# Interleaving the router's logits with the first expert products over the last attention block

## The edit

The order of the items of `DL15` and the slots that they take are changed. Before, the items fill the slots from the front: 9 logits; 7 logits and 2 M tiles; 6 M tiles; none. After, every third slot is left empty, and each chunk takes six items: 6 logits; M, 2 logits, M, 2 logits; the same again; M, 2 logits, 3 M. An M tile is the first item of chunks 2, 3 and 4. DVE's wait for the block before moves along with the first M tile.

```diff
-DL15 = ([("glog", tt) for tt in range(NTO)]
-        + [("mmq", 0, 0, 0), ("mmq", 0, 0, 1), ("mmq", 0, 1, 0),
-           ("mmq", 0, 1, 1), ("mmq", 1, 0, 0), ("mmq", 1, 0, 1),
-           ("mmq", 1, 1, 0), ("mmq", 1, 1, 1)])
+_GL = [("glog", tt) for tt in range(NTO)]
+_MM = [("mmq", 0, 0, 0), ("mmq", 0, 0, 1), ("mmq", 0, 1, 0),
+       ("mmq", 0, 1, 1), ("mmq", 1, 0, 0), ("mmq", 1, 0, 1),
+       ("mmq", 1, 1, 0), ("mmq", 1, 1, 1)]
+DL15 = (_GL[0:6] + [_MM[0], _GL[6], _GL[7], _MM[1], _GL[8], _GL[9],
+                    _MM[2], _GL[10], _GL[11], _MM[3], _GL[12], _GL[13],
+                    _MM[4], _GL[14], _GL[15]] + _MM[5:8])
...
+_DEAL_GS = [gs for gs in range(36) if gs % 3 != 2]
...
 def _dl15_qc(qc):
-    return list(range(9 * qc, min(9 * qc + 9, len(DL15))))
+    return [_DEAL_GS.index(gs) for gs in range(9 * qc, 9 * qc + 9)
+            if gs % 3 != 2]
...
                         elif pj == 15 and dealt < 9 and k % 3 == 1:
-                            di = 9 * qc + dealt
-                            if di < len(DL15):
-                                pe_deal15(di)
-                                dealt += 1
+                            gs = 9 * qc + dealt
+                            dealt += 1
+                            if gs % 3 != 2:
+                                pe_deal15(_DEAL_GS.index(gs))
...
-                if i == NTO:
+                if (Q, ic, jc) == (0, 0, 0):
                     W(dv, ("av", 14, 3, 31))
```

## The program it belongs to

```python
xn = layernorm(x)
# attention: 16 "heads" of 64 columns over the reshaped projections
Q = (xn @ Wq.T).reshape(H, b, s, 64)        # K, V alike
out = softmax(Q K^T) V                      # no scale
y = out + xn
attn = (y - mean(y)) / sqrt(var(y) + eps)   # over all rows and columns of a batch
# experts
logits = xn @ w_gate.T                      # 8 experts, top 2, softmax gates
ffn = sum_e gates[:, e] * ((xn @ w_in[e].T) @ w_out[e].T)
result = x + attn + ffn
```

## The kernel as it stood

| | us |
|---|---|
| time, two runs | 5578.12 and 5882.02 |
| the profiled execution, time | 5577.84 |
| the profiled execution, span of the slowest core | 5576.1 |
| PE busy in the span | 4678.4 (84%) |
| ACT busy in the span | 2384.1 (43%) |
| DVE busy in the span | 1393.9 (25%) |
| last attention block, first logits item to last output copy | 3810.4 to 4071.1 |

### Profiler output for the unedited kernel

The page is one execution under the profiler, slowest core; times in us unless marked ns, Lnnn a source line. Parts: engine busy times, 40 slices in busy tenths (PEclk is TensorE's granted clock), DMA queues, the critical chain, the costliest instruction groups (busy, mean ns, idle before and its releaser), DMA issues.

```text
span 5576.1 us, 63165 instructions; the slowest of 8 cores (5556.3 to 5576.1 us)
## 1 busy us (share of the span) xinstructions
PE 4678.4 (84%) x19689; PEld 1794.5 (32%) x19844; DVE 1393.9 (25%) x3704; ACT 2384.1 (43%) x2275; POOL 146.3 (3%) x290
## 2 busy tenths in 40 slices
PE   3688888888888985888888888889849999999994
PEld 2333333332332113333233333332214444444441
DVE  3311211112112014121211211111033334444445
ACT  1466666666666541666666666665510000000000
POOL 1000000000000000000000000000000000000000
PEclk8898989999898556999898999996769999999997
DMA  4100000000000001000000000003007755557743
GB/s 67 18 1 5 5 1 5 1 5 5 1 5 4 1 4 28 4 5 1 5 5 1 5 1 5 5 1 61 1 8 113 121 90 91 88 94 121 115 70 87
DMA packets 86065, 173.97 MB, mean 31 GB/s; under 512 B 4864, under 2 KB 4864, under 8 KB 85760
## 3 DMA queue, kind: packets, MB, share of 16 engines
q0 software_dynamic: 83456, 161.54, 18.4%
q1 hardware_dynamic: 2304, 8.39, 0.4%
HBM read 323.06 MB, written 8.39 MB: 59 GB/s over the span
## 4 chain that ended last, share of the span: by engine, by line
PE 67%; ACT 15%; issue 5%; DVE 5%; DMA 4%; DVEq 2%; ACTq 0%; POOL 0%; POOLq 0%
PE P_S L477 17%; PE P_OT L383 15%; ACT AR L313 14%; PE P_S L542 13%; PE P_B L357 5%; PE P_A L357 5%; PE P_OT L560 4%; DMA AR<-woutT 3%; PE P_B L560 2%; PE P_A L560 2%; DMA xstg<-xb 1%; DVEq L686 1%; DVE gsc L687 1%; ACT AR L323 1%; PE P_B L366 1%
## 5 line engine op out<-in xcount | busy, mean ns | idle before, releaser
L313 ACT ACTIVATE AR<-P_S,consts 128x1024 bf16<-128x1024 f32 x2048 | 2255.7, 1113 | 1327.4 <-PE P_S L477 1323.1
L383 PE MATMUL P_OT<-AR 128*65 128x512 bf16 x4096 | 1369.5, 419 | 236.0 <-ACT AR L313 235.5
L477 PE MATMUL P_S<-AR 64*128 64x512 bf16 x4096 | 1385.9, 426 | 4.4 <-DVE xnTb L648 1.6
L542 PE MATMUL P_S<-AR 128*128 128x512 bf16 x3951 | 876.3, 382 | 83.2 <-DVE AR L802 57.5
L383 PEld LDWEIGHTS P_OT<-AR 128*65 128x65 bf16 x4096 | 350.8, 116 | 1026.6 <-issue 1008.4
L542 PEld LDWEIGHTS P_S<-AR 128*128 128x128 bf16 x4032 | 395.4, 98 | 562.6 <-issue 94.1
L477 PEld LDWEIGHTS P_S<-AR 64*128 64x128 bf16 x4096 | 243.9, 97 | 948.0 <-issue 942.0
L804 DVE TENSOR_TENSOR AR<-P_S,AR 128x512 bf16<-128x512 f32 x380 | 262.8, 692 | 418.9 <-PE P_S L542 418.9
L576 DVE CAST AR<-P_A 64x256 bf16<-64x256 f32 x256 | 106.5, 416 | 900.0 <-PE P_A L357 900.0
L576 DVE CAST AR<-P_B 64x256 bf16<-64x256 f32 x256 | 106.5, 416 | 893.6 <-PE P_B L357 893.6
L357 PE MATMUL P_B<-xnTb,AR 128*65 128x256 bf16 x2048 | 322.0, 309 | 0.0
(11 more groups left out here) (107 smaller groups left out, 1687.2 us busy)
## 6 DMA issues: line engine op xcount, KB each, us to landing
AR<-winN POOLq DMA_DIRECT2D x64, 1024.0 KB, 15.5
AR<-woutT POOLq DMA_DIRECT2D x64, 1024.0 KB, 24.7
xstg<-xb POOLq DMA_DIRECT2D x80, 256.0 KB, 4.7
out<-AR SPq DMA_DIRECT2D x16, 512.0 KB, 2.9
AR<-wqT POOLq DMA_DIRECT2D x2, 1024.0 KB, 14.0
AR<-wkT POOLq DMA_DIRECT2D x2, 1024.0 KB, 25.5
AR<-wvT POOLq DMA_DIRECT2D x2, 1024.0 KB, 36.1
identsb<-idin POOLq DMA_DIRECT2D x1, 32.0 KB, 2.1
```

The costliest lines, as they stand in the source:

```text
L313: inst = ac.activation(AR[:, R_PT + sl * 1024: R_PT + (sl + 1) * 1024], stb[:, 0:1024], AF.Exp, bias=consts[:, 0:1])
L383: last = pe.matmul(pOT[0:65, hq * 512:(hq + 1) * 512], lhs, rhs, start=(k == 0), stop=(k == 31))
L477: last = pe.matmul(stb[0:128, hq * 512:(hq + 1) * 512], lhs, rhs, start=True, stop=True)
L542: last = pe.matmul(BK[bk][:, 0:512], lhs, rhs, start=(kt == 0), stop=(kt == 7))
```

## A guess before measuring

The last attention block's chunks were taken to pace with TensorE's clock, on the path to the expert stage; savings of 10, 3, 9 and 1.3 us gave 23, up to 30, and 5578 us was forecast to become 5553, range 5530 to 5590.

## Measured

Faster: a run takes 0.57% less time than it did.

The changed kernel takes 5540.88 us where the kernel before takes 5578.22 us (medians of all executions). The ratio of the undisturbed ones is 0.9943, with a 95% interval of 0.9925 to 0.9961: faster by 0.6%, or 32 us (21 to 42). A program on all eight cores has some executions in which a die runs at a lower clock; they are in the medians and are left out of every ratio here.

What follows compares the result with a forecast made beforehand.

Steps and rivals of the forecast that it cites:

- The change removes no work, and the time should fall by the clock alone: Last projection block of attention: an M item at the second step of chunks 2, 3 and 4 should bring near full clock.
- The clock stays up between M tiles: Last attention block: attention steps alone still held the clock at 1.00, with 7.6 exponentials in 10 us.
- The prediction's rival: Clock falls to half between M items: chunk 3 takes 72 us, chunks 2 and 4 lose 8 to 10; 5612 us, within 2%.
- a sum of 23 us (up to 30): Four attention chunks: 10, 3, 9 and 1.3 us less in chunks 2, 3, 4 and 1; 30 with cheaper M items.
- put at 1.0 us: Cost of each logit item in chunk 2 after, an estimate; about 0.45 us was read in chunk 1 at half clock.
- put at 2.3 us: Most that an M item costs, from chunk 3 before: 56 us less 32 steps of 1.32 us, over six items.
- the chunk's slow start: Start of a chunk before its clock rises: 2 us added to the sums of chunks 2 and 4 after.
- the three chunks after: Chunks 2, 3 and 4 of the changed kernel, forecast at 53, 53 and 55 us.
- a step of attention: One exponential's step in the last attention block at clock 1.00, put at 1.32 us; 2.0 us at 0.50.
- Chunks 2 and 4 before: Kernel before, last attention block: 63 us for chunk 2 and 64 us for chunk 4, forecast to fall by 10 and 9.
- 1.3 us was forecast for three logit items fewer: Chunk 1 of the last attention block, at clock 0.50: loses three logit items, 1.3 us less.

## Review

### Why the prediction was right, and where its sum was off

The forecast was 5553 us, and 5540.88 us was measured, where the kernel before takes 5578.22 us. All chunk times here run from one output copy to the next, and so hold about 6 us of transposes.

**The main cause.** A chunk of attention (32 steps: scores, one exponential, output matmuls) in which TensorE is granted 0.50 (1.2 GHz) takes about 70 us, and one with the clock lifted at its second step takes about 51. One M tile (eight packed matmuls, 128 rows by 128 columns of weights, 512 moving columns) lifts it, and the attention steps then hold it until PE's pause in the transposes at the chunk's end. The kernel before had its first M tile at step 22 of chunk 2 and none in chunk 4; the change puts one at the second step of chunks 2, 3 and 4. Those chunks went from 69.3, 57.8 and 69.7 us to 53.0, 51.9 and 55.8. The clock's gain is in chunks 2 and 4. Chunk 3 had an M tile at its second step before as well, at a clock of 0.94, and its 5.9 us are the price of the four M tiles that left it for chunk 4 (1.4 us each), where it is paid again. With only one M tile moved, to the second step of chunk 4, that chunk took 51.0 us and not 69.7. With the M tiles in the last slots of the same chunks the kernel took as long as before (0.9995 of the time, 0.9982 to 1.0007). And eight extra matmuls whose results are thrown away, in a block from which nothing was moved, took its chunks from 69.6 and 69.5 to 50.8 and 51.1 us.

**The change removes no work, and the time should fall by the clock alone: right.** ACT's busy time went from 2384.1 to 2385.1 us, DVE's from 1393.9 to 1394.1.

**The clock stays up between M tiles: right.** The prediction read this from 10 us at the end of chunk 3 before, at a clock of 1.00 with no item in it. With a single tile, moved into chunk 4, the clock held 1.00 from 4020 to 4050 us and on to the chunk's end. The prediction's rival was that short logit matmuls and empty slots let the clock fall back to half between M tiles, for 5612 us. It did not happen: from 3890 to 3920 us of chunk 2 the clock was 1.00 with logit items, an M tile and an empty slot in it.

**The size: a sum of 23 us (up to 30) was forecast, and the four chunks gave 36.8.** The forecast of 5553 us is itself 25 us less than 5578, and not 23. The terms that were mis-sized:

- A logit item (one router tile, eight matmuls of 8 columns) at full clock was put at 1.0 us, an estimate that no row carried. Chunk 2 after, with two M tiles and four logit items, took 53.0 us; a chunk with a single M tile took 51.0 and a further M tile costs 1.4 us, which leaves (53.0 - 51.0 - 1.4)/4 = 0.15 us for a logit item; in chunk 3, with 51.9 us, nothing is left. Over the ten logit items of chunks 2 to 4 that is 8 to 10 us.
- An M tile was put at 2.3 us, from (56 - 32 x 1.32)/6. The window of 56 us held about 4 us of the transposes before the chunk (it opened at 3945 us; the copy ahead of it was at 3943.57, and the chunk after it began 5.8 us behind its copy), and the chunk's slow start, which the sum then added once more. Chunks with one and with six tiles took 51.0 and 58.2 us, which makes 1.4 us an M tile. That is 0.9 us for each of the eight tiles, 7 us. The same 4 us made chunk 3 before too long, 56 us for 51.8, and hid that much of the gap.
- The rest of the 18 us by which the three chunks after were put too long (53, 53 and 55 us, against 47, 46 and 50 without the transposes) is a step of attention, which took 1.27 us and not 1.32, and the slow start, 1 to 3 us in all.

Chunks 2 and 4 before were read well: 63 and 64 us, against 69.3 and 69.7 by the copies less 6 us of transposes. So 18 - 4 = 14 us of gain were missed, the difference between 23 and 36.8.

**Where the steps stand at full clock.** A chunk of 32 exponentials with one M tile took 45 us without the transposes, 1.4 us a step with the slow start in it. At half clock PE was busy throughout (61.81 of 63 us in a chunk without items) and ACT for 35.57 us. At full clock neither is busy throughout: in 10 us of the fast stretch ACT was busy for 8.65 and PE for 8.69. Every second step, ACT waits 0.34 us for PE's scores and PE waits 0.33 us for ACT's exponential, so that two steps take 2.54 us, of which ACT's two exponentials are 2.20. That is why twice the clock gives 27% of the chunk and not half: a step can't fall below ACT's 1.1 us at any clock of PE.

**Which half of the edit did it.** With only the new order the kernel took 0.9959 of the time before (0.9939 to 0.9978), with only the new slots 0.9996 (0.998 to 1.0012). The order lifts the clock early in chunk 2. The slots matter since they leave M tiles over for chunk 4; about 10 of the 36.8 us come only from both together.

**Chunk 1: 0.7 us less, where 1.3 us was forecast for three logit items fewer.** It has no M tile and stayed at 0.50. With the new order in the old slots it has an M tile at step 19, and took 65.0 us at a clock of 0.65. Whether one can stand earlier is open: the expert weights that the tile reads are still being loaded through most of this chunk (DMA share 0.78, against 0.00 in the others).

### What to carry to other kernels

Read the granted clock by stage, and ask which instruction came just before it rose and what PE did before it fell. Where a stage runs slowly at half clock with PE shown busy, try one dense group of full-array matmuls that has to be done anyway right behind each pause of PE, rather than packing such groups together where the clock is up already. If there is none, even a thrown-away one can pay: here a burst of 3.3 us made a chunk 18 to 19 us shorter.

### What the hardware showed that was not expected

Eight extra matmuls whose results are thrown away were added at the second step of chunks of an earlier block that has no other work. With 64 rows they did not lift the clock, where the same with 128 rows did, in the same execution: 72.6 and 50.8 us a chunk, at 0.50 and 0.96, and so on each of the eight cores (72.6, and 50.3 to 50.8). Both had 512 moving columns. Nor do attention's own matmuls (64 rows by 128 columns, and 128 rows by 65, in turns) lift it. This is a window behind the burst of 64 rows:

```profile
1890.00:1900.00 10.00, 10.00 (x22) 1.57 (x20) 0.00 (x0) 5.80 (x6) 0.00 (x0) 0.50 0.00 0
```

PE is shown busy for 10.00 of 10 us, and the clock is 0.50. Yet the same matmuls hold the clock once it is up, at a lower busy share (8.69 of 10 us). Only one 64-row burst per core was run, in one profiled execution.

A rise was also seen behind another kind of group. In an ordinary chunk of the kernel before (the last of block 15), the first item is a projection group of 128 rows by 65 columns with only 256 moving columns. The timeline of PE there, and then windows of the same stretch:

```profile
3751.78 1.92 PE L357 MATMUL P_B<-xnTb,AR 128*65 128x256 bf16 x8
3753.49 1.06 PE L383 MATMUL P_OT<-AR 128*65 128x512 bf16 x2
```

```profile
3750.00:3755.00 5.00, 5.00 (x16) 2.16 (x16) 1.10 (x4) 2.12 (x2) 0.00 (x0) 0.51 0.00 0
3755.00:3760.00 5.00, 4.67 (x24) 1.77 (x22) 0.42 (x1) 3.37 (x4) 0.00 (x0) 1.00 0.00 0
```

A group that keeps PE busy for 1.92 us, with 65 columns of weights, goes before the same rise. The chunks of the other blocks all begin with such a group, and windows over the four chunks of block 15 show a clock of 0.85, 0.91, 0.91 and 0.94. That it is this group that lifts the clock there fits, but was not tested by taking it away.

So that PE is shown busy is not enough to lift the clock here. The Trainium skill, page "TensorE: Matmul & The Clock Gate", section "What's actually happening", says that "the default state is throttled, and activity releases the throttle", and puts this down to how busy PE has been. The levels agree with these traces (0.50 or 1.00 in every window that holds no change). That busy time alone releases the clock does not agree: the burst with 64 rows kept PE busy for 3.61 us and the one with 128 rows for 3.30, and PE was shown busy for whole chunks at 0.50. Here the measurement decides.

The clock falls in the pause at a chunk's end: in chunk 2 after the change it was 0.69 over the 6 us from 3926 us on, in which PE was busy for 2.26 us with small transposes. Whether keeping PE busier there would hold it was not tried.
